# Attention and expert layer: high parts one set later on ScalarE, the keys' bound beside the last set

### Which function is being tuned?

```python
# x: 2 x 1024 tokens of 512; 32 query heads of 16, 8 key heads
xq, xk, xv = x @ Wq, x @ Wk, x @ Wv
xq, xk = rotary(xq), rotary(xk)            # pairs turned by cos and sin
scores = einsum(xq, xk) / sqrt(16)         # causal
x = layernorm(x + softmax(scores) @ xv @ Wo)
x = layernorm(x + moe(x) + shared_ffn(x))  # 16 experts, 2 for each token
```

### What was edited?

On ScalarE the square of set i stands ahead of the high part of set i - 1, in place of behind it; the copy of the values moves from a chunk's third set to its second, the norm of a chunk is made beside the first set of the next one, and its high part behind that. The high part of the last set moves to VectorE. The keys' bound (the least of the keys' norms, which needs only the first set of a chunk) is worked out on VectorE beside the last set but one, through the values' bank v_ps; the least of all norms, for `loose`, follows apart from it, between the two halves of the last set's multiplication. GpSimd copies the bound into the keys' rows, where VectorE did.

```diff
--- before.py
+++ after.py
@@ -96,6 +96,7 @@
     top_least, top_turned, top_done = sem("top_least"), sem("top_turned"), sem("top_done")
     SET_STORES, NORM_STORES = 4, 2 * SETS
     K_HALF = KC // 2
+    LAST = CHUNKS * N_SETS - 1
 
     def rows_of(s):
 
@@ -190,46 +191,62 @@
         split_w(2)
         split_x(1)
 
-        def norms(n):
+        def make_norm(n):
 
             act.wait_ge(summed, (n + 1) * N_SETS)
             if n >= 1:
                 act.wait_ge(norm_low, n)
             nc.scalar.activation(norm[0:96], small[0:96], ACT.Copy, scale=-0.5).then_inc(normed, 1)
 
+        def norm_to_high(n):
+
             act.wait_ge(normed, n + 1)
             if n >= 1:
                 act.wait_ge(norm_stored, n * NORM_STORES * DMA)
             nc.scalar.activation(norm_hi[0:96], norm[0:96], ACT.Copy).then_inc(norm_high, 1)
 
+        def square(i):
+            s = i % N_SETS
+            rows = rows_of(s)
+
+            act.wait_ge(projected, 2 * i + 2)
+            if i >= 1:
+                act.wait_ge(summed, i)
+            nc.scalar.activation(sq[rows], acc[s][rows], ACT.Square).then_inc(squared, 1)
+
+        def make_high(i):
+            n, s = divmod(i, N_SETS)
+            rows = rows_of(s)
+
+            act.wait_ge(turned, i + 1)
+            if n >= 1:
+                act.wait_ge(stored[s], n * SET_STORES * DMA)
+            nc.scalar.activation(parts[rows, s, :, 0, :], rot[i % 2][rows], ACT.Copy).then_inc(high, 1)
+
+
         for n in range(CHUNKS):
             for s in range(N_SETS):
-                i, rows = n * N_SETS + s, rows_of(s)
-
-                act.wait_ge(projected, 2 * i + 2)
-                if i >= 1:
-                    act.wait_ge(summed, i)
-                nc.scalar.activation(sq[rows], acc[s][rows], ACT.Square).then_inc(squared, 1)
+                i = n * N_SETS + s
+                square(i)
                 if s == 0:
                     if n >= 1:
+                        make_norm(n - 1)
                         act.wait_ge(v_turned, n)
                     nc.scalar.activation(v_t[P // 2:P], acc[0][P // 2:P], ACT.Copy).then_inc(v_copied, 1)
-                elif s == 2:
+                elif s == 1:
 
                     act.wait_ge(v_turned, n + 1)
                     nc.scalar.activation(values[:, n * TILES:(n + 1) * TILES, :], v_ps[:].rearrange("p (t d) -> p t d", d=P), ACT.Copy
                                          ).then_inc(v_kept, 1)
-                if n == CHUNKS - 1 and s == N_SETS - 1:
-                    norms(n)
-
-                act.wait_ge(turned, i + 1)
-                if n >= 1:
-                    act.wait_ge(stored[s], n * SET_STORES * DMA)
-                nc.scalar.activation(parts[rows, s, :, 0, :], rot[i % 2][rows], ACT.Copy).then_inc(high, 1)
-                if s == 0 and n + 2 < CHUNKS:
+                if i == LAST:
+                    make_norm(n)
+                if i >= 1:
+                    make_high(i - 1)
+                if s == 0 and n >= 1:
+                    norm_to_high(n - 1)
+                if s == 1 and n + 2 < CHUNKS:
                     split_x(n + 2)
-            if n < CHUNKS - 1:
-                norms(n)
+        norm_to_high(CHUNKS - 1)
 
     def vector(dve):
         tt = nc.vector.tensor_tensor
@@ -250,18 +267,20 @@
         split_w(1)
         split_w(2)
 
-        def multiply(i):
+        def multiply_half(i, j):
             n, s = divmod(i, N_SETS)
             rows, at = rows_of(s), n * CHUNK % SEQ
-            for j, table in enumerate((cos_s, sin_s)):
-                if j == 0:
-
-                    dve.wait_ge(squared, i + 1)
-                    if i >= 1:
-                        dve.wait_ge(turned, i)
-                by = table[rows, at:at + CHUNK].unsqueeze(1).to_broadcast([rows.stop, 2, CHUNK])
-                last = tt(prod[rows, 2 * j:2 * j + 2, :], acc[s][rows], by, ALU.mult)
-            last.then_inc(products, 1)
+            if j == 0:
+
+                dve.wait_ge(squared, i + 1)
+                if i >= 1:
+                    dve.wait_ge(turned, i)
+            by = (cos_s, sin_s)[j][rows, at:at + CHUNK].unsqueeze(1).to_broadcast([rows.stop, 2, CHUNK])
+            return tt(prod[rows, 2 * j:2 * j + 2, :], acc[s][rows], by, ALU.mult)
+
+        def multiply(i):
+            multiply_half(i, 0)
+            multiply_half(i, 1).then_inc(products, 1)
 
         def turn(i):
             rows, r = rows_of(i % N_SETS), rot[i % 2]
@@ -289,56 +308,57 @@
             dve.wait_ge(norm_high, n + 1)
             tt(norm_lo[0:96], norm[0:96], norm_hi[0:96], ALU.subtract).then_inc(norm_low, 1)
 
-        def set_bound(parity, z):
-            at = 64 * z + 32
-
-            dve.wait_ge(k_blank, 2 * parity + z + 1)
-            nc.vector.tensor_scalar(k_st[parity][at:at + 3, :], k_st[parity][at:at + 3, :], 0.0, bound[at:at + 3, 0:1],
-                                    ALU.mult, ALU.add).then_inc(bounded, 1)
-
         dve.wait_ge(table_in, 2 * DMA)
-        LAST = CHUNKS * N_SETS - 1
         for i in range(LAST):
             n, s = divmod(i, N_SETS)
             multiply(i)
             turn(i)
+            if i == LAST - 1:
+
+                dve.wait_ge(summed, (CHUNKS - 1) * N_SETS + 1)
+                nc.vector.tensor_reduce(least[0:32, n:n + 1], small[0:32, :], AX.X, ALU.max).then_inc(top_least, 1)
+                dve.wait_ge(top_least, 1)
+                nc.vector.tensor_scalar(least[0:32, n:n + 1], least[0:32, n:n + 1], -0.5, None, ALU.mult).then_inc(top_least, 1)
+                dve.wait_ge(top_least, 2)
+                nc.vector.tensor_reduce(least_row[0:32, :], least[0:32, :], AX.X, ALU.min).then_inc(top_least, 1)
             if i >= 1:
                 make_low(i - 1)
-            if s == 1 and n >= 1:
+            if s == 0 and n >= 1:
                 find_least(n - 1)
                 split_norms(n - 1)
 
-        multiply(LAST)
-        dve.wait_ge(normed, CHUNKS)
-        nc.vector.tensor_reduce(least[0:96, CHUNKS - 1:CHUNKS], norm[0:96, :], AX.X, ALU.min).then_inc(top_least, 1)
-        dve.wait_ge(top_least, 1)
-        nc.vector.tensor_reduce(least_row[0:96, :], least[0:96, :], AX.X, ALU.min).then_inc(top_least, 1)
-
         dve.wait_ge(top_turned, 1)
-        nc.vector.tensor_reduce(k_one[:], small[0:1, 0:KV_HEADS], AX.X, ALU.min).then_inc(top_least, 1)
-        nc.vector.tensor_reduce(all_one[:], small[0:1, 0:96], AX.X, ALU.min).then_inc(top_least, 1)
-        dve.wait_ge(top_least, 4)
-
-        nc.vector.tensor_scalar(loose[:], all_one[:], -SAFE_NORM / 2, None, ALU.is_lt).then_inc(top_done, 1)
-
+        nc.vector.tensor_reduce(k_one[:], v_ps[0:1, 0:KV_HEADS], AX.X, ALU.min).then_inc(top_least, 1)
+        multiply_half(LAST, 0)
         dve.wait_ge(top_turned, 2)
 
-        nc.vector.tensor_scalar(less_one[:], small[:, P:P + 1], 1.0, None, ALU.subtract).then_inc(top_done, 1)
-        dve.wait_ge(top_done, 2)
+        nc.vector.tensor_scalar(less_one[:], v_ps[:, P:P + 1], 1.0, None, ALU.subtract).then_inc(top_done, 1)
+        dve.wait_ge(top_done, 1)
 
         for z, row in enumerate(BOUND_ROWS):
             half = slice(64 * z, 64 * z + 64)
             nc.vector.tensor_scalar(bound[half, :], less_one[half, :], ident[half, row:row + 1], 1.0, ALU.mult, ALU.add
                                     ).then_inc(top_done, 1)
-        dve.wait_ge(top_done, 4)
-        for z in range(2):
-            set_bound(0, z)
+
+        dve.wait_ge(normed, CHUNKS)
+        nc.vector.tensor_reduce(least[0:96, CHUNKS - 1:CHUNKS], norm[0:96, :], AX.X, ALU.min).then_inc(top_least, 1)
+        dve.wait_ge(top_least, 5)
+        nc.vector.tensor_reduce(least_row[0:96, :], least[0:96, :], AX.X, ALU.min).then_inc(top_least, 1)
+
+        dve.wait_ge(top_turned, 3)
+        nc.vector.tensor_reduce(all_one[:], small[0:1, 0:96], AX.X, ALU.min).then_inc(top_least, 1)
+        dve.wait_ge(top_least, 7)
+
+        nc.vector.tensor_scalar(loose[:], all_one[:], -SAFE_NORM / 2, None, ALU.is_lt).then_inc(top_done, 1)
+        multiply_half(LAST, 1).then_inc(products, 1)
         turn(LAST)
         make_low(LAST - 1)
-        for z in range(2):
-            set_bound(1, z)
+
+        dve.wait_ge(turned, LAST + 1)
+        dve.wait_ge(stored[SETS], (CHUNKS - 1) * SET_STORES * DMA)
+        nc.vector.tensor_copy(parts[:, SETS, :, 0, :], rot[LAST % 2][:]).then_inc(high, 1)
+        make_low(LAST)
         split_norms(CHUNKS - 1)
-        make_low(LAST)
 
     def gpsimd(pool):
 
@@ -369,6 +389,13 @@
                 pool.wait_ge(k_blank, 2 * p + z + 1)
                 nc.gpsimd.memset(q_st[p][rows, :, :].bitcast(F32), 1.0).then_inc(q_ones, 1)
                 pool.wait_ge(q_ones, 2 * p + z + 1)
+
+        pool.wait_ge(top_done, 3)
+        for p in range(2):
+            for z in range(2):
+                rows = slice(64 * z + 32, 64 * z + 35)
+                nc.gpsimd.tensor_copy(k_st[p][rows, :], bound[rows, 0:1].to_broadcast([3, SEQ])).then_inc(bounded, 1)
```

(13 more changed lines are left out.)

### What does the profiler show before the change?

The page is one execution under the profiler, slowest core; times in us unless marked ns, Lnnn a source line. Parts: engine busy times, 40 slices in busy tenths (PEclk is TensorE's granted clock), DMA queues, the critical chain, the costliest instruction groups (busy, mean ns, idle before and its releaser), DMA issues.

```text
span 751.8 us, 12188 instructions
## 1 busy us (share of the span) xinstructions
PE 703.4 (94%) x4348; PEld 440.5 (59%) x4348; DVE 420.6 (56%) x762; ACT 435.3 (58%) x593; POOL 172.7 (23%) x170
## 2 busy tenths in 40 slices
PE   4999949999999999999979999998999999999993
PEld 3666723333333333333358888887777777778882
DVE  2678885555646464654647643582333333444996
ACT  3444449999999999999926543111222222331245
POOL 0435015000000000000007402134333332206881
PEclk9999959999999999999999999999999999999997
DMA  8144777466657575755384225109955555424674
GB/s 309 60 137 148 188 210 209 85 98 106 108 88 121 103 122 84 138 101 93 101 249 132 85 83 170 41 1 329 378 167 164 166 169 158 151 85 116 169 236 165
DMA packets 58284, 109.46 MB, mean 146 GB/s; under 512 B 11568, under 2 KB 23472, under 8 KB 58224
## 3 DMA queue, kind: packets, MB, share of 16 engines
q1 hardware_dynamic: 40864, 70.90, 38.2%
q0 software_dynamic: 6320, 20.71, 9.7%
q10 hardware_dynamic: 11040, 17.04, 6.3%
HBM read 72.19 MB, written 31.98 MB: 139 GB/s over the span
## 4 chain that ended last, share of the span: by engine, by line
PE 56%; issue 12%; ACT 9%; DVE 7%; DMA 7%; POOL 6%; SPq 2%; ACTq 0%; DVEq 0%; POOLq 0%
PE out_ps L852 12%; PE ring L835 10%; PE bank L1670 10%; ACT prob L727 6%; PE bank L1541 5%; PE bank L1501 5%; PE bank L1680 5%; POOL y_g L1085 4%; PE bank L1586 3%; PE bank L1651 2%; DVE prod L263 2%; DMA w<-in_w_qkv 2%; DMA q_st<-m_scratch 2%; DVE rot L272 1%; DVE prob L815 1%
## 5 line engine op out<-in xcount | busy, mean ns | idle before, releaser
L727 ACT ACTIVATE prob<-ring 128x1024 f32<-128x1024 f32 (+1 forms) x320 | 266.6, 1028 | 3.6 <-PE ring L835 3.6
L852 PE MATMUL out_ps<-prob,v_st 128*32 128x512 f32 (+3 forms) x1536 | 158.6, 500 | 2.4 <-DVE prob L815 1.2
L835 PEld LDWEIGHTS ring<-q_st,k_st 64*128 64x128 f32 x768 | 66.5, 187 | 135.2 <-ACT prob L727 91.9
L835 PE MATMUL ring<-q_st,k_st 64*128 64x512 f32 (+3 forms) x768 | 131.1, 412 | 7.5 <-DMA q_st<-m_scratch 3.8
L815 DVE TENSOR_TENSOR prob<-prob,cap 128x256 f32<-128x256 f32 (+1 forms) x192 | 99.9, 539 | 67.5 <-ACT prob L727 65.9
L1670 PE MATMUL bank<-w_all,x_t 128*128 x376 | 91.6, 386 | 0.1
L1670 PEld LDWEIGHTS bank<-w_all,x_t 128*128 128x128 f32 x376 | 67.7, 190 | 9.2 <-issue 0.3
L1232 ACT ACTIVATE gate<-bank 128x128 f32<-128x128 f32 x47 | 13.0, 277 | 102.0 <-PE bank L1670 102.0
L1079 POOL DMA_INDIRECT x_g<-x_scratch,table x47 | 44.5, 946 | 97.3 <-PE bank L1651 95.6
L852 PEld LDWEIGHTS out_ps<-prob,v_st 128*32 128x32 f32 x1536 | 33.6, 108 | 42.5 <-issue 28.9
L1430 DVE TENSOR_TENSOR acts<-bank,gate 128x128 f32<-128x128 f32 x47 | 13.7, 292 | 77.6 <-ACT gate L1232 77.6
(11 more groups left out here) (218 smaller groups left out, 1116.4 us busy)
## 6 DMA issues: line engine op xcount, KB each, us to landing
y_scratch<-y ACTq DMA_DIRECT2D x47, 256.0 KB, 2.5
q_scratch<-parts SPq DMA_DIRECT2D x32, 256.0 KB, 3.3
q_st<-q_scratch SPq DMA_DIRECT2D x32, 256.0 KB
w_all<-in_w_gate_up SPq DMA_DIRECT2D x16, 512.0 KB, 8.9
k_st<-k_scratch SPq DMA_DIRECT2D x96, 64.0 KB
q_st<-q_scratch SPq DMA_DIRECT2D x32, 128.0 KB
rows<-in_x SPq DMA_DIRECT2D x4, 1024.0 KB, 9.1
o_c<-o_t SPq DMA_DIRECT2D x64, 64.0 KB, 3.9
```

What stands on the lines that cost most here:

```text
L727: nc.scalar.activation(prob_view(kt, j, a, b), score_view(ring[n % 3], kt, half, j), ACT.Exp, scale=SCALE).then_inc(expd, 1)
L835: last = nc.tensor.matmul(view[:, 2 * z + jj if j is None else z, :], k_st[parity][rows, kt * P:(kt + 1) * P], q_st[parity][rows, jj, a:b] ...
L852: last = nc.tensor.matmul(out_ps[VW * h:VW * (h + 1), a:b], v_st[g % 2][:, kt, :], prob_of(kt)[:, h, a - first_of(kt):b - first_of(kt)], s ...
```

### What were the times without the change?

| what | value |
|---|---|
| median of 3 runs | 752.13 us |
| the profiled execution's own time | 753.53 us |
| its span in the profile | 751.8 us |
| TensorE busy | 703.4 us (94%) |
| ScalarE busy | 435.3 us (58%) |
| VectorE busy | 420.6 us (56%) |
| GpSimd busy | 172.7 us (23%) |
| DMA, mean over the span | 146 GB/s |

### What did the forecast say?

TensorE was taken to set the projections up to 95 us, then SyncE's queue, then ScalarE's attention stream. 4.7 us by TensorE and queue plus 1.0 us by the high part: 5.7 us less, 746.4 us, range 744.0 to 749.6.

### Faster or slower?

The kernel now needs 0.73% less time.

The changed kernel takes 747.07 us (median of 4 runs, 746.09 to 747.80) against 752.25 us: 5.2 us less, ratio 0.9927 with a 95% interval of 0.9912 to 0.9941. The profiled execution has a span of 746.0 us, where the kernel before had 751.8 us.

The account below looks back on a forecast made before the run.

Parts of the forecast that it names:

- TensorE's waits for squares: Projections up to 95 us: with high parts one set later, about 4.1 of 5.2 us waits go before TensorE's last projection.
- SyncE's run of transfers moves with the low part at its head: SyncE's queue, 75.68 to 99.66 us: its first store waits for a low part, so all moves 4 to 5.5 us forward.
- The landings move with the issues: Start of attention: landings that release first scores (104.39 us) and norm_hi move forward with SyncE's run, 4 to 5.5 us.
- The 4.7 us of the sum: The forecast's term for gain by TensorE and SyncE's queue together, ahead of the attention.
- The last high part leaves ScalarE: Right ahead of the first exponential at 107.21 us: ScalarE no longer makes this 1.04 us copy; 1.0 us gained.
- The bound's early place and GpSimd's writes bring nothing and cost nothing: VectorE gives up four bound writes; GpSimd's four should end before the loads land; no term in the sum.
- The way to no gain: SyncE's issues or GpSimd's three-partition writes take longer, scores start unchanged, 752 us; within 0.2% was given 0.07.
- The attention keeps the shift: Attention behind the start is one stream on ScalarE, so the whole 5.7 us shift is kept.

### Why was the prediction right?

It said 746.4 us with a range of 744.0 to 749.6 us, and 747.07 us and 745.40 us were measured in two timings, 5.2 and 7.1 us under the kernel before. One of its steps, on the landings, was wrong, and the first of these times is near the forecast in part by luck, as told below. The main cause of the measured outcome is the new order on ScalarE: with the squares ahead of the high parts of the set before, and the bound and the last high part left as they were, the kernel took 747.34 us and, in a second timing, 748.76 us, against 752.50 us both times (ratios 0.9932 and 0.9945). With the bound and the last high part moved but the old order kept it took 751.29 us (0.9988).

- **TensorE's waits for squares.** About 4.1 us were to go before the last projection. The waits for squares fell from 5.2 to 1.0 us in total, 4.2 us, and the last projection's end moved from 95.18 to 90.36 us, 4.8 us. With the old order kept and the rest changed, TensorE still waited for squares 4.6 us in seven waits. Right. The other 0.6 us lie within what executions differ by: in six profiled executions with the new order the last projection ended between 90.05 and 91.14 us.
- **SyncE's run of transfers moves with the low part at its head.** The run was to move by 4 to 5.5 us. The run is SyncE's unbroken row of stores and loads from the keys' store to the norms' load. The keys' store moved by 5.4 us, from 75.68 to 70.32 us. The norms' load at its end moved by 6.8 us: the run itself also got shorter, 22.5 us in place of 24.0 us. Right in kind, a little small.
- **The landings move with the issues.** This step failed. It let the landings that start the attention move by as much as their issues, as if a landing were the issue plus a fixed time. The DMA engines were nearly full (a mean busy share of 0.94 to 1.09 in every four microseconds from 78 to 98 us; before the change it was 0.93 to 1.10 from 82 to 102 us), and from the issue of the norms' load to the first scores it took 8.2 us in one execution of the changed kernel and 5.3 us in another, 4.7 us before the change. So 6.8 us at the issue became 3.4 or 5.9 us at the scores, and as much at norm_hi, the high part of the norms on ScalarE, which waits for the norms' store and stands ahead of the exponentials. The 4.7 us of the sum lie between the two because two errors pulled against each other: the issue moved by 2 us more than the sum had, and the landing gave 3.4 or 0.9 us back. That they nearly cancel is luck. With the queries and keys of the attention's second group loaded behind the norms, and nothing left out, norm_hi followed the last issue by 1.4 us in place of 6.2 us, and the kernel took 743.28 us (ratio 0.9877): some 2 to 4 us of the gain had gone into that queue. The Trainium skill, page "DMA: Bandwidth & Descriptors", section "Queues, rings and completion order", says that on each DMA engine the descriptors of a queue are consumed in ring order; by that rule small loads at the end of a long run wait for what was issued before them, and this run agrees.
- **The last high part leaves ScalarE.** 1.04 us were to go ahead of the first exponential. With the old order kept the first exponential moved from 107.21 to 106.27 us, 0.94 us, while scores and norm_hi stayed at 104.39 and 105.73 us; the time fell by 1.2 us (ratio 0.9988, 0.9978 to 0.9998). Right. With the new order kept and the high part put back on ScalarE, the first exponential again stood behind it, and the kernel took 747.70 us (0.9946, 0.9930 to 0.9962), which is slower than the whole change in the median, but clear of only the second of its two timings (0.9912 to 0.9941 and 0.9893 to 0.9924).
- **The bound's early place and GpSimd's writes bring nothing and cost nothing.** The prediction gave neither a term in the sum and let GpSimd's writes end before the loads land. No cost or gain is seen while the loads land last. VectorE's own writes of the bound ended before the norms landed for the first group (98.05 against 98.63 us with the new order alone). GpSimd's four writes took 4.7 us and were done at 98.03 us, before the first scores (101.02 us); in every other execution with these writes and the loads in their old order they were done ahead of the scores as well, by 0.7 us at the least. A small delay of the landings by these writes is not excluded: with them and the new order the first scores came at 101.02, 99.80 and 98.50 us, without them at 98.63 and 98.98 us. Once the second group's loads stand behind the norms, the scores start at 97.26 us and no landing holds them: either these writes or VectorE's last product with the branch behind it does; which of them is not shown.
- **The way to no gain** was that longer issues or GpSimd's writes hold the scores where they were. Neither happened; the issues of the run took less time, not more.
- **The attention keeps the shift.** The first and the last exponential are 269.4 us apart before and after, in the second execution 268.4 us. Right. The span of the profiled execution fell by 5.8 us where the exponentials moved by 4.4 us; the stretch behind the last exponential took 373.5 to 375.2 us in the eight profiled executions, 373.5 us in two of them, one with the old order and one with the new, so that a single profile does not give the gain to better than 1 to 2 us.

### What carries over to other kernels?

Where an in-order engine does one job that feeds the next engine (a square, an eviction) and one that only feeds a store, put the job that feeds the engine first and let the other trail by one step: here that gave 5.2 and 3.7 of 752 us in two timings. Do not take a transfer's landing as issue plus a fixed time where the DMA engines are full: here that time was 4.7, 8.2 and 5.3 us for the same loads. Look at their busy share around it, and if they are full, ask what stands ahead of it in the queue and could go behind. With full DMA engines one profile of one kernel is not enough to compare landings by 2 us: take a second one of the same kernel before reading a cause into it.

### What did the runs show of the hardware that had not been expected?

A subtraction on VectorE with both inputs in SBUF took 5.64 us where its like take 1.21 us. It began while GpSimd ran its own subtraction of x (timeline of VectorE, then of GpSimd, in the changed kernel):

```profile
49.30 5.64 DVE L299 TENSOR_TENSOR parts<-rot,parts 64x1024 fp32r<-64x1024 f32 x1
...
48.73 5.13 POOL L377 TENSOR_TENSOR x_lo<-xs,x_hi 128x2048 fp32r<-128x2048 f32 x1 [14.66 <-ACT x_hi L182]
```

GpSimd ended at 53.86 us and VectorE at 54.94 us, about one undisturbed duration later. The same shows beside GpSimd's copies of the bound (93.37 to 98.03 us): the two halves of the last turn took 0.95 and 1.52 us where 0.68 us is usual.

```profile
96.18 0.95 DVE L291 TENSOR_TENSOR rot<-prod 128x512 f32<-128x512 f32 x1
97.05 1.52 DVE L292 TENSOR_TENSOR rot<-prod 128x512 f32<-128x512 f32 x1
```

VectorE's multiplication of the accumulator in PSUM by a table in SBUF, at 94.94 us in the midst of GpSimd's copies, took its usual 1.20 us. The Trainium skill, page "SBUF — State Buffer", section "Who interferes with whom", says that a VectorE instruction with two inputs in SBUF contends with a GpSimd instruction that reads SBUF; the trace agrees. The long subtraction cost nothing that the waits show: in the changed kernel TensorE's only wait up to 92 us is the 1.0 us for the last square.

The second surprise is the scatter of landings while the DMA engines are full: 8.2 and 5.3 us from the issue of the same loads to the scores, in two executions of one kernel. Where it was 8.2 us the mean busy share of the 16 engines was still 0.14 from 99.5 to 101 us, just ahead of the scores at 101.02 us; in the other it was 0.11 from 98 to 99 us, around the scores at 98.50 us. By this the two executions differ in how long the last part of the queued work took.
